# Every second pair of attention scores on two row halves of the array, issued behind the value products

### Which function is being tuned?

```python
# B 8 sequences, S 512, E 256, H 16 heads, D = 16
Q, K, V = heads(query, Wq, bq), heads(key, Wk, bk), heads(value, Wv, bv)
scores = jnp.einsum('bhqd,bhkd->bhqk', Q, K) / jnp.sqrt(jnp.float32(D))
scores = scores + adj[None, None, :, :]
scores = jnp.where(mask == 0, jnp.float32(-jnp.inf), scores)
weights = jax.nn.softmax(scores, axis=-1)
out = jnp.einsum('bhqk,bhkd->bhqd', weights, V)
```

### What does the change do?

The condition for a score by itself goes from every even unit to the units with u % 4 == 2, so only the second pair of each four heads keeps its old form and place: a score over 128 rows on either side of a `turn`. The first pair of each four (u % 4 == 0 and the next) is issued by `score_pair`: two products over 64 rows each, at row 0 and at row 64 of the array, into two different PSUM banks, one right behind the other. They stand one slot earlier than the first of the pair stood, behind the `turn` and the value products of that slot and ahead of that slot's stages of the other blocks. The waits of a score are now a function of their own, `ready`, called for each of the two with the same counts. The score's scratch, banks, inputs and the programs of the other engines are as they were.

```diff
-                def score(a, u):
+                def ready(a, u):
+
                     qt, h = unit(u)
                     if h == 0:
                         pe.wait_ge(sems[f"q_in{qt % 2}"], at(f"q_in{qt % 2}", a, 16 * 8 * (qt // 2 + 1)))
...
                     if a == 0 and u == 0:
                         pe.wait_ge(setup["zeros"], 4)
+
+                def score(a, u):
+                    qt, h = unit(u)
+                    ready(a, u)
                     mm(ps[(a * UNITS + u) % S_BANKS][:, :], q_st[:, qt % 2, h, :], k_st[:, h // 2, :], True, True).then_inc(sems["score"], 1)
+
+                def score_pair(a, u):
+
+                    qt, h = unit(u)
+                    for r in range(2):
+                        ready(a, u + r)
+                        half = slice(r * P // 2, (r + 1) * P // 2)
+                        pe.matmul(ps[(a * UNITS + u + r) % S_BANKS][:, :], q_st[half, qt % 2, h + r, :], k_st[half, h // 2, :],
+                                  start=True, stop=True, tile_position=(r * P // 2, 0)).then_inc(sems["score"], 1)
...
                 for s_ in range(SLOTS):
                     a, u = divmod(s_ - LEAD, UNITS)
-                    if 0 <= a < B and u % 2 == 0:
+                    if 0 <= a < B and u % HG == 2:
                         score(a, u)
                     b, v = divmod(s_ - LEAD - LAG, UNITS)
                     if 0 <= b < B:
                         turn(b, v)
-                    if 0 <= a < B and u % 2 == 0:
+                    if 0 <= a < B and u % HG == 2:
                         score(a, u + 1)
                     a, v = divmod(s_ - LEAD - PV, UNITS)
                     if 0 <= a < B and v % HG == 0:
                         pv(a, v // HG)
+                    a, u = divmod(s_ + 1 - LEAD, UNITS)
+                    if 0 <= a < B and u % HG == 0:
+                        score_pair(a, u)
                     a, v = divmod(s_ - LEAD - OUT - 1, UNITS)
                     if 0 <= a < B and v % AH == 0:
                         turn_out(a, v // AH)
```

### What did one profiled run look like?

One profiled execution on the slowest core, in us unless ns is written; L12 is line 12 of the kernel. 1 busy time (PEld: TensorE's weight loads), 2 busy tenths in 40 slices (PEclk: granted clock), 3 DMA queues, 4 the chain that ended last, 5 costly groups with the idle time before them and its releaser, 6 DMA issues. The chain is left out here.

```text
span 1230.4 us, 29926 instructions
## 1 busy us (share of the span) xinstructions
PE 1123.4 (91%) x10292; PEld 833.1 (68%) x10292; DVE 1008.8 (82%) x2536; ACT 780.5 (63%) x1452; POOL 640.0 (52%) x561
## 2 busy tenths in 40 slices
PE   4578999999999999999999999999999999987797
PEld 2346677777777677777777676767877676765554
DVE  5867888888879887888878887888788887878686
ACT  2224776767776677667676676767566676677532
POOL 4563576337832584446742783457542783330376
PEclk9789999999999999999999999999999999999999
DMA  7053105400523024400631034301431033252013
GB/s 213 0 120 83 49 10 143 125 27 27 129 83 91 27 71 95 134 6 27 155 94 54 27 94 100 110 9 59 122 96 52 27 86 77 71 163 95 14 33 139
DMA packets 101812, 96.52 MB, mean 78 GB/s; under 512 B 17341, under 2 KB 76992, under 8 KB 100896
## 3 DMA queue, kind: packets, MB, share of 16 engines
q1 hardware_dynamic: 92912, 76.42, 20.9%
q0 software_dynamic: 6528, 17.57, 6.3%
q10 hardware_dynamic: 2224, 0.62, 0.2%
HBM read 71.49 MB, written 27.26 MB: 80 GB/s over the span
## 5 line engine op out<-in xcount | busy, mean ns | idle before, releaser
L1005 ACT ACTIVATE T<-T,nmx 128x512 f32<-128x512 f32 x512 | 369.3, 724 | 203.0 <-DVE nmx L1411 200.3
L1411 DVE CUSTOM_DVE_ANT_0 T<-ps,am 128x512 f32<-128x512 f32 x512 | 348.2, 685 | 83.2 <-PE ps L557 80.9
L753 PE MATMUL pt<-ident,T 128*128 128x128 f32 x2048 | 310.7, 274 | 19.0 <-ACT PT L967 18.0
L753 PEld LDWEIGHTS pt<-ident,T 128*128 128x128 f32 x2048 | 247.2, 141 | 96.3 <-issue 40.4
L557 PE MATMUL ps<-k_st,q_st 128*128 128x512 f32 x512 | 258.2, 505 | 10.1 <-DMA q_st<-q_d 9.6
L967 ACT COPY PT<-pt 128x512 f32<-128x512 f32 x352 | 201.9, 574 | 16.7 <-PE pt L753 16.6
L1500 POOL TENSOR_TENSOR dmask<-triu,dA 128x1024 fp32r<-128x1024 f32 x64 | 133.2, 2147 | 49.8 <-DVE dA L1207 49.7
L772 PE MATMUL po<-PT,va 128*17 128x128 f32 x4096 | 137.8, 275 | 16.0 <-issue 8.3
L772 PEld LDWEIGHTS po<-PT,va 128*17 128x17 f32 x4096 | 102.5, 97 | 39.5 <-issue 38.2
L1538 POOL TENSOR_TENSOR rr<-se,nhalf 128x1 f32<-128x1 f32 x32 | 21.3, 664 | 204.9 <-DVE se L1293 194.2
L1475 POOL TENSOR_TENSOR xc<-xc,ygT 128x512 f32<-128x512 f32 x90 | 119.0, 1322 | 13.4
(11 more groups left out here) (231 smaller groups left out, 1974.0 us busy)
## 6 DMA issues: line engine op xcount, KB each, us to landing
k_st<-k_d SPq DMA_DIRECT2D x256, 64.0 KB, 2.2
q_st<-q_d SPq DMA_DIRECT2D x256, 64.0 KB, 2.4
am<-in_mask SPq DMA_DIRECT2D x8, 1024.0 KB, 5.5
k_d<-kp SPq DMA_DIRECT2D x32, 256.0 KB, 2.6
am<-in_adj POOLq DMA_DIRECT2D x8, 1024.0 KB, 10.7
q_d<-qp SPq DMA_DIRECT2D x128, 64.0 KB, 1.6
xio<-in_x SPq DMA_DIRECT2D x8, 512.0 KB, 4.5
xio<-in_ctxT SPq DMA_DIRECT2D x8, 512.0 KB, 4.1
```

The costliest lines, as they stand in the source:

```text
L753: ins = pe.transpose(pt[u % 2][:, kt * P:(kt + 1) * P], T[:, u % RING, kt * P:(kt + 1) * P], ident[:, :])
L1005: act.activation(T[:, u % RING, :], T[:, u % RING, :], ACT.Exp, bias=nmx[:, u % RING:u % RING + 1], scale=-1.0).then_inc(sems["probs"], 1)
L1411: dve.tensor_tensor_reduce(T[:, u % RING, :], ps[(a * UNITS + u) % S_BANKS][:, :], ams[a % 2][:, qt, :], -1.0, 3e38, ALU.add, ALU.min, nmx ...
```

### How fast was the old version?

| | before |
|---|---|
| median of 3 runs | 1239.28 us (1235.81 to 1243.9) |
| span of the profiled execution | 1230.4 us |
| PE (TensorE matmul) busy | 1123.4 us (91%), 10292 instructions |
| PEld (weight load) busy | 833.1 us (68%) |
| DVE (VectorE) busy | 1008.8 us (82%) |
| ACT (ScalarE) busy | 780.5 us (63%) |
| POOL (GpSimd) busy | 640.0 us (52%) |

### What was predicted before the run?

TensorE was taken to bound the kernel where the change acts. Of 52 us of PE work saved (40 to 64), 65 to 70%, 35 us, was taken as net: 1239 - 35 = 1204 us, 1178 to 1236 in 8 of 10 cases.

### Faster or slower?

The kernel now needs 0.68% more time.

| | before | after |
|---|---|---|
| median of the runs on one chip | 1239.0 us (4 runs) | 1247.18 us (4 runs, 1243.69 to 1249.61) |
| ratio of after to before | | 1.0068, 95% interval 1.0035 to 1.0101 |
| the profiled execution's own time and its span | span 1230.4 us | 1243.69 us, span 1241.9 us |
| PE busy | 1123.4 us | 1125.6 us |
| PEld busy | 833.1 us | 813.7 us |

The account below looks back on a forecast made before the run.

Parts of the forecast that it names:

- 52 us off TensorE's work: PE work saved over 128 pairs, from a range of 40 to 64 us; 65 to 70% of it, 35 us, taken as net gain.
- That TensorE bounds the attention: In the middle stretches TensorE is busy 144.15 and 144.71 of 150 us, VectorE only 125.56 and 129.02.
- That the two halves run at once: The pair's two 64-row products overlap, as value products on four column tiles seem to, saving 0.31 to 0.50 us a pair.
- That a pair cost 1.01 us before: Two full-row scores on PE, each priced at 258.2/512 = 0.50 us, cost 1.01 us a pair, in 128 pairs.
- That a pair of halves costs 0.50 to 0.70 us: On PE, a pair costs one score plus at most the second half's weight load of 0.19 us.
- The 0.19 us of the second load, "bare" between the halves: In the slower case, halves don't overlap and the second's weight load stands exposed in 128 pairs, 24 us.
- the forecast's other side: No overlap, bare second loads and unpaid earlier query waits: about 1262 us; chance of slower by over 1%: 0.13.
- That VectorE's row maxima would find their scores sooner: The pair comes ahead of its slot's other stages, shortening VectorE's wait for scores; idle ahead of row maxima was 83.2 us.
- Queries wanted a slot sooner, 10 us: PE needs queries about 2 us sooner; if a third of the blocks wait 1 us more, 10 us goes back.

### Why was the prediction wrong?

It forecast 1204 us (1178 to 1236); the kernel took 1247.18 us against 1239.0, 0.7% slower. The main cause: the forecast took 52 us off TensorE's work, and only 5.3 us went. Overlapping the two halves is worth 0.23 us in each of 128 pairs, and 0.15 us of it is spent at the border between the 64-row form and the full rows behind it (a pair and the turn, the four transposes, behind it took 1.00 us on full rows, 1.15 us on one and the same half, 0.91 us on two). What was left was outweighed by 7.5 us more of waits and 6.8 us more for a lower granted clock. The table is made from one profile of each kernel, from the first score to the feed-forward stage. "Clock" is the length of each stretch times the share of full clock that was not granted in it; "work" is the rest, without the waits.

```
us                                      work   clock   waits   stretch
before                                 990.7     6.8    55.3    1052.8
after                                  985.4    13.7    62.8    1061.9
pair on full rows, at the new place    995.0     3.4    58.7    1057.1
pair on halves, in its own slot        986.2    15.4    61.0    1062.5
pair on full rows, in its own slot     990.0    10.2    57.9    1058.1
single scores on halves, old order    1053.6     5.1    36.7    1095.4
both products on the same half        1011.5     6.8    55.3    1073.5
```

Most of the loss may come already with the new order of the scores: with the same order and full-row scores the kernel took 1.0054 times the time of before (1.0024 to 1.0085), which overlaps the 1.0068 (1.0035 to 1.0101) of the change.

- **That TensorE bounds the attention: right.** With scores on 64 rows at their old places, where the three instructions score, turn, score took 1.44 us and not 1.01, the kernel took 1280.59 us, 3.5% more.
- **That the two halves run at once: right.** With both products on one and the same half, the pair took 0.66 us from its start to the next instruction and the kernel 1257.22 us; on two halves it was 0.43 us and 1247.18 us. By the Trainium skill, "TensorE: Matmul & The Clock Gate", section "The mechanism", products on different row groups run concurrently; the 0.66 against 0.43 us agree with that.
- **That a pair cost 1.01 us before: the step that failed.** The prediction divided the busy time of the scores (258.2 us) by 512. That time is the length of a pipelined instruction; the next one starts 0.32 to 0.34 us after it. Two scores and the turn between them took 1.01 us in all (0.34 + 0.35 + 0.32), so the scores' share of what could be saved was 0.66 us and not 1.01. The profile of before held the warning: transposes of 274 ns filled 310.7 us for 2048, 0.15 us each. That a mean far above the share of one in the busy time is a sign of overlap was used for the value products and not asked of the scores.
- **That a pair of halves costs 0.50 to 0.70 us: too high, yet the saving too large.** It cost 0.43 us. It did not shorten PE by the difference, because the prediction left out the neighbours. The turn behind it took 0.49 us where it had taken 0.35 to 0.36 us between two scores and 0.43 us behind a pair on full rows. Its weight loads began with its first product; between full-row scores they began 0.21 us ahead. The saving was thus 0.10 us at that place, 13 us by 128, and 8.6 us in the sum over the stretch (12 us without the clock's share), in place of the 52 us that the sum used. The other stages took back 6.7 us of the 12.
- **The 0.19 us of the second load, "bare" between the halves: not found.** The two loads together took 0.19 us. The bare loads stood at the borders to the other form, which the forecast's other side did not name. (By its own terms, 1239 + 24 us and then the 10 us for queries, that side came to 1273 us and not the 1262 us it gave.) By the Trainium skill, "TensorE: Matmul & The Clock Gate", section "The mechanism", a weight load overlaps running products only when the row groups differ. The trace of this kernel shows another border: loads over all rows began 0.21 us ahead while a score over all rows was streaming, and not while products of 64 rows were. The measurement decides.
- **That VectorE's row maxima would find their scores sooner: not seen.** Its idle time ahead of them was 83.2 us before and 82.6 us after.
- **Queries wanted a slot sooner, 10 us: right in kind, too dear.** PE's wait for them rose from 9.6 to 13.8 us, 4.2 us of the 7.5 us more of waits. With the pair of halves back in its own slot the wait was 11.5 us and the ratio 1.0074, no better than 1.0068, so it is not the whole of the loss.
- **What the new order costs otherwise is not settled.** With both scores of a pair side by side on full rows it came to 0.54% (0.24 to 0.85) at the new place, behind the value products, and to 0.30% (0.06 to 0.54) at the head of the pair's own slot; the intervals overlap. At the new place TensorE's work rose by 4.3 us, 3.7 us of it in the stages of the other blocks; in the pair's own slot it did not rise (990.0 against 990.7 us). A single stage is easily overrated here: the product of the state with the projections (two instructions) took 0.96 us ahead of a turn and 0.51 us ahead of a score, but a score behind it took 0.64 us and not 0.32 us, so that only about 0.1 us of the difference is a loss. How much the granted clock took is told in the last section.

### What carries over to other kernels?

Price an instruction of a pipelined engine by the distance from its start to the next start, in the neighbourhood where it will stand, not by its busy time over its count; here that was 0.32 against 0.50 us. A product on part of the rows is a change of form at both ends: put as many as possible behind each other (a pair cost 0.43 us for two, single ones 0.43 us each), and place them where no load was taken ahead in any case. Behind the value products a score's load began with its product in either form, and the pair there made nothing ahead of it longer; a half score behind a turn made the turn 0.59 us long and not 0.35. Taking the alternation of score and turn apart was free by itself on full rows (1.00 us in place of 1.01); it was the 64-row form that bared the loads of the turn.

### What did the runs show of the hardware?

Between full rows and 64 rows no load was taken ahead, in either direction: at the borders shown in this document the load starts 0 to 0.01 us before its product. The turn behind a full-row score has its first load 0.21 to 0.23 us before. In the other direction, the load of a score behind a turn began 0.32 us after the turn's first product when the score was on full rows and 0.58 us after it when it was on 64. Two concurrent products of 512 columns took 0.43 us, two on the same 64 rows 0.66 us, two on full rows in a row 0.57 us: the smaller form is not the cheaper one by itself.

The granted clock of TensorE fell for short stretches in all kernels: between the first score and the feed-forward stage three times in the kernel before and seven times in the changed one, worth 6.8 and 13.7 us (the table above has the others). One of the falls, in the changed kernel (columns: stretch, length, PE busy and count, PEclk, DMA share, GB/s):

```profile
892.00:894.00 2.00, 2.00 (x20) 1.00 0.02 4
894.00:896.00 2.00, 2.00 (x11) 0.53 0.04 8
896.00:898.00 2.00, 2.00 (x14) 0.50 0.00 0
898.00:900.00 2.00, 2.00 (x34) 0.50 0.00 0
900.00:902.00 2.00, 2.00 (x12) 0.76 0.00 0
```

It is a fall from 2.4 to 1.2 GHz with PE busy throughout; from 891.49 to 895.03 us it had run products of only 8 columns each. The kernel before has a fall as long amid the same products, from 886 to 893 us, so this one is not part of the difference; and the kernel with the moved pair on full rows ran them at 893 to 896 us with no fall. Three of the other six falls in the changed kernel came within 2 us of a wait of PE for queries of 1.6 to 2.4 us, and three behind waits of 0.6 to 1.5 us for other things. But waits for queries as long, of 2.4 and 2.2 us, were followed by none.

These are single profiles. Over the executions the mean granted clock was 0.9815 in the kernel before (22 executions), 0.9792 in the changed one (4), 0.9774 with the pair of halves in its own slot (7), 0.9791 and 0.9802 with full pairs there and at the new place (9 and 10), and 0.9832 with single halves (4). The 22 times of the kernel before follow it, from 1230.93 us at 0.987 to 1242.78 us at 0.976. An estimate from this: 0.0023 of 1240 us, about 3 of the 8 us that the change cost, are the clock's. Whether the new order brings the falls about, through its longer waits, was not shown.
